# Ranking of key scores: six of eight blocks on VectorE inside the down stage

## The edit

VectorE and the DMA queue go over the batches of the down stage in a loop unrolled by 8 instead of 2. Once eight batches have stored their scores, the block of 128 rows is loaded back, and VectorE ranks it during the next eight batches: one operation between the quantisation and the norm, one between the norm and the key scores, and in the last three of the eight batches further ones behind the key scores. Blocks 0 to 5 are ranked so and kept in SBUF (`G.ranked`); the ranking stage loads and ranks the last two, and turns all eight. The operations of a block are the same as before, and one copy (`begun`) is added.

```diff
@@ down_phase, DMA queue
+                def load_rows(r):
+                    for i in range(2):
+                        sp.wait_ge(S[f"sc_out{i}"], r * (16 * BB // 2) + 16 * BB // 2)
+                        sp.sem_inc(S["sp_waited"], 1)
+                    sp.wait_ge(S["rows_read"], r + 1)
+                    sp.sem_inc(S["sp_waited"], 1)
+                    sp.dma_start(rows[:], G.sc.rearrange("(r b) h t -> r (b h) t", b=BB)[r]).then_inc(S["rows_in"], 16)
+
                 def body(at):
+                    if at.j is not None and at.off == BB + 2:
+                        load_rows(at.j)
...
-                over_batches(sp, body, 3, 3)
+                over_batches(sp, body, 3, 8, unroll=BB)
@@ down_phase, VectorE
+                def begun(r):
+                    dve.wait_ge(S["rows_in"], r * 16 + 16)
+                    v.tensor_copy(row[:], rows[:]).then_inc(S["rows_read"], 1)
+
+                def eight_largest(r, n):
...
+                    steps.apart()
+                    v.max(best[:], work[:] if n else row[:]).then_inc(S["ranked"], 1)
+
+                def struck(r, n):
+                    dve.wait_ge(S["ranked"], ranked(r, 2 * n + 1))
+                    steps.apart()
+                    v.match_replace(work[:], best[:], work[:] if n else row[:], -3e38).then_inc(S["ranked"], 1)
+
+                def kept(r):
...
+                    v.tensor_tensor(keep[:], work[:], row[:], ALU.not_equal).then_inc(S["ranked"], 1)
+                def counted(r):
...
+                    v.tensor_tensor_scan(cum[:], ones[:], keep[:], 0.0, ALU.mult, ALU.add).then_inc(S["ranked"], 1)
+                def placed(r):
...
+                    v.tensor_tensor(cum[:], cum[:], keep[:], ALU.mult).then_inc(S["ranked"], 1)
+                def stored(r):
...
+                    v.tensor_scalar(G.ranked[:, bass.ds(r * T, T)], cum[:], -1.0, None, ALU.add).then_inc(S["ranked"], 1)
+
+                def early(at):
+                    n = at.off - FIRST
+                    if n == 0:
+                        begun(at.j)
+                        eight_largest(at.j, 0)
+                    elif n <= 5:
+                        eight_largest(at.j, n)
+                    elif n == 6:
+                        eight_largest(at.j, 7)
+                    else:
+                        counted(at.j)
+
+                def middle(at):
+                    n = at.off - FIRST
+                    if n <= 5:
+                        struck(at.j, n)
+                    elif n == 6:
+                        struck(at.j, 7)
+                    else:
+                        placed(at.j)
+
+                def late(at):
+                    n = at.off - FIRST
+                    if n == 5:
+                        eight_largest(at.j, 6)
+                    elif n == 6:
+                        kept(at.j)
+                    elif n == 7:
+                        stored(at.j)
+
                 def body(at):
                     residual(at)
                     if at.j is not None or at.off + 2 < NB:
                         quantised(at.plus(2))
+                    if at.j is not None:
+                        early(at)
                     norm3(at)
+                    if at.j is not None:
+                        middle(at)
                     if at.j is not None or at.off > 0:
                         key_scores(at.plus(-1))
+                    if at.j is not None:
+                        late(at)
                     if at.j is not None or at.off + 2 < NB:
                         low(at.plus(2))
-
+                    if at.j is not None and at.off - FIRST == 5:
+                        struck(at.j, 6)
+
+                FIRST = BB + 4
...
-                over_batches(dve, body, 4, 2, [steps])
+                over_batches(dve, body, FIRST, 2, [steps], unroll=BB)
@@ topk_phase
-                sp.dma_start(sc[:], G.sc.rearrange("(r b) h t -> (b h) r t", r=R)).then_inc(S["sc_in"], 16)
+                sp.dma_start(sc[:], G.sc.rearrange("(r b) h t -> (b h) r t", r=R)[:, R - 2:R]).then_inc(S["sc_in"], 16)
...
-                for r0 in range(0, R, 2):
-                    rows = range(r0, min(r0 + 2, R))
+                for rows in (range(R - 2, R),):
...
                 for r in range(R):
-                    pe.wait_ge(S["rank_ready"], r + 1)
+                    if r >= R - 2:
+                        pe.wait_ge(S["rank_ready"], r - R + 3)
+                    ranked = rank[:, r % 2] if r >= R - 2 else G.ranked[:, r * T:(r + 1) * T]
```

More of the change, by code:

```diff
@@ L1300, in down_phase @@
         power = tmp("power", [P, KT])
+        rows = tmp("rows", [P, T])
+        row = tmp("row", [P, T])
+        work = tmp("work", [P, T])
+        best = tmp("best", [P, 8])
+        keep = tmp("keep", [P, T])
+        ones = tmp("ones", [P, T])
+        cum = tmp("cum", [P, T])
         norm = Norm(tmp, 1)
@@ L1311, in down_phase @@
             "part1_ready", "part2_ready", "q_ready", "kw_ready", "sc_ready", "sc_turned", "scT_ready", "h2_out0",
-            "h2_out1", "q_out0", "q_out1", "kv_out0", "kv_out1", "sc_out0", "sc_out1", "dve_step", "dve_waited", "power_ready", "var_ready", "root_ready")}
+            "h2_out1", "q_out0", "q_out1", "kv_out0", "kv_out1", "sc_out0", "sc_out1", "rows_in", "rows_read", "ranked", "sp_waited", "dve_step", "dve_waited", "power_ready", "var_ready", "root_ready")}
+        BB = P // H
+        PER = 2 * (TOPK // 8) + 4
         with nc.Block() as block:
@@ L1555, in key_scores, with ranked @@
                     v.tensor_tensor(kv[:, at.slot, :, 2, :], rest[:], kv[:, at.slot, :, 1, :], ALU.subtract).then_inc(S["part2_ready"], 1)
+                def ranked(r, n):
+                    return r * PER + n
+                def begun(r):
+                    dve.wait_ge(S["rows_in"], r * 16 + 16)
+                    v.tensor_copy(row[:], rows[:]).then_inc(S["rows_read"], 1)
+                def eight_largest(r, n):
+                    if n:
+                        dve.wait_ge(S["ranked"], ranked(r, 2 * n))
+                    else:
+                        dve.wait_ge(S["rows_read"], r + 2)
+                    steps.apart()
+                    v.max(best[:], work[:] if n else row[:]).then_inc(S["ranked"], 1)
@@ new lines, in struck @@
+                def struck(r, n):
[3 more added lines that the diff above has]
+                def kept(r):
+                    dve.wait_ge(S["ranked"], ranked(r, PER - 4))
+                    v.tensor_tensor(keep[:], work[:], row[:], ALU.not_equal).then_inc(S["ranked"], 1)
+                def counted(r):
+                    dve.wait_ge(S["ranked"], ranked(r, PER - 3))
+                    v.tensor_tensor_scan(cum[:], ones[:], keep[:], 0.0, ALU.mult, ALU.add).then_inc(S["ranked"], 1)
@@ new lines, in placed @@
+                def placed(r):
+                    dve.wait_ge(S["ranked"], ranked(r, PER - 2))
+                    v.tensor_tensor(cum[:], cum[:], keep[:], ALU.mult).then_inc(S["ranked"], 1)
+                def stored(r):
+                    dve.wait_ge(S["ranked"], ranked(r, PER - 1))
+                    v.tensor_scalar(G.ranked[:, bass.ds(r * T, T)], cum[:], -1.0, None, ALU.add).then_inc(S["ranked"], 1)
[10 more added lines that the diff above has]
+                        counted(at.j)
@@ L1560, in body @@
                         quantised(at.plus(2))
+                    if at.j is not None:
+                        early(at)
                     norm3(at)
+                    if at.j is not None:
+                        middle(at)
                     if at.j is not None or at.off > 0:
                         key_scores(at.plus(-1))
+                    if at.j is not None:
+                        late(at)
                     if at.j is not None or at.off + 2 < NB:
                         low(at.plus(2))
+                    if at.j is not None and at.off - FIRST == 5:
+                        struck(at.j, 6)
+                FIRST = BB + 4
+                v.memset(ones[:], 1.0).then_inc(S["rows_read"], 1)
                 for n in range(2):
@@ L1580, in tmp @@
             return own.enter_context(nc.sbuf_tensor("t_" + name, shape, dt))
-        sc = tmp("sc", [P, R, T])
+        sc = tmp("sc", [P, 2, T])
         work = tmp("work", [P, 2, T])
@@ L1606, in _ @@
                 dve.wait_ge(S["sc_in"], 16)
-                for r0 in range(0, R, 2):
-                    rows = range(r0, min(r0 + 2, R))
+                for rows in (range(R - 2, R),):
                     for n in range(TOPK // 8):
-                        left = {r: work[:, r % 2] if n else sc[:, r, :] for r in rows}
+                        left = {r: work[:, r % 2] if n else sc[:, r % 2, :] for r in rows}
                         for r in rows:
@@ L1617, in _ @@
                     for r in rows:
-                        steps.behind(v.tensor_tensor(keep[:, r % 2], work[:, r % 2], sc[:, r, :], ALU.not_equal))
```

(6 more changed lines are left out.)

## What the kernel has to compute

```python
h = h + _L0_ffn_ref(_layernorm(h, axis=-1), ...)      # ends with o @ lpbq_dequant(w_down).T
# second attention, x = _layernorm(h):
q = proj(Wq); k = proj(Wk); v = proj(Wv)              # (b, 16 heads, t, 16)
idx_scores = jnp.einsum('bhtd,d->bht', k, w_score)
_, top_idx = jax.lax.top_k(idx_scores, top_k)         # top_k = 64
k_sparse = jnp.take_along_axis(k, idx, axis=2)
v_sparse = jnp.take_along_axis(v, idx, axis=2)
```

## The kernel as it stood

| | before |
|---|---|
| median of 3 runs | 3431.73 us |
| the profiled execution's own time | 3425.55 us |
| its span in the profile | 3423.8 us |
| TensorE matmul busy | 3059.3 us (89%) |
| VectorE busy | 2670.7 us (78%) |
| ScalarE busy | 2056.7 us (60%) |
| GpSimd busy | 613.3 us (18%) |
| mean granted TensorE clock | 0.972 of full speed |

### Its profile

One profiled execution on the slowest core, in us unless ns is written; L12 is line 12 of the kernel. 1 busy time (PEld: TensorE's weight loads), 2 busy tenths in 40 slices (PEclk: granted clock), 3 DMA queues, 4 the chain that ended last, 5 costly groups with the idle time before them and its releaser, 6 DMA issues. The chain is left out here.

```text
span 3423.8 us, 101105 instructions
## 1 busy us (share of the span) xinstructions
PE 3059.3 (89%) x37075; PEld 2414.2 (71%) x37075; DVE 2670.7 (78%) x4820; ACT 2056.7 (60%) x3176; POOL 613.3 (18%) x484
## 2 busy tenths in 40 slices
PE   1899999999899888799979999998199999999998
PEld 1555555555788677687868888887177777777776
DVE  8566666666566799878868888887889989898996
ACT  2888888888455566577744445444045555555554
POOL 3111111111000477600001111111011111111111
PEclk8999999999999999999989999999599999999999
DMA  1011111111677799899967767775123333333331
GB/s 40 29 43 46 46 43 43 43 43 50 216 263 266 272 334 334 296 344 356 359 230 248 243 241 242 245 245 190 65 92 109 109 109 110 110 110 110 110 110 59
DMA packets 174147, 561.03 MB, mean 164 GB/s; under 512 B 20759, under 2 KB 42762, under 8 KB 174090
## 3 DMA queue, kind: packets, MB, share of 16 engines
q1 hardware_dynamic: 174090, 560.27, 46.2%
HBM read 273.82 MB, written 286.26 MB: 164 GB/s over the span
## 5 line engine op out<-in xcount | busy, mean ns | idle before, releaser
L786 ACT ACTIVATE a_e<-a0ps_scores 128x768 f32<-128x768 f32 x512 | 389.2, 817 | 72.8 <-PE a0ps_scores L673 69.4
L1376 PE MATMUL dps_down<-w_downT_hi,d_ohl 128*128 128x256 f16 x1536 | 276.1, 275 | 18.3 <-DVE d_ohl L1520 18.3
L948 PE MATMUL sps_ps<-x_hi,w_upT_hi 128*128 (+1 forms) x768 | 211.1, 275 | 44.2 <-DVE s_largest L1146 39.3
L948 PE MATMUL pps_ps<-x_hi,w_upT_hi 128*128 (+1 forms) x768 | 210.5, 274 | 35.7 <-ACT p_ui L1241 20.7
L2058 DVE RECIPROCAL b_rec<-bps_sums 128x512 f32<-128x512 f32 x64 | 214.9, 3357 | 32.7 <-DVE b_x L518 24.7
L1172 POOL TENSOR_TENSOR s_gs<-s_gi,s_sig 128x1536 int32<-128x1536 int32 x64 | 221.0, 3454 | 92.0 <-DVE s_sig L1152 92.0
L948 PE MATMUL gps<-x_hi,w_gateT_hi 128*128 (+1 forms) x768 | 210.3, 274 | 10.7 <-DVE x_lo L1034 10.7
L688 PE MATMUL a0ps_values<-a_e,a_xv 128*32 128x256 f32 (+1 forms) x4096 | 219.5, 332 | 0.2 <-ACT a_e L786 0.2
L1376 PE MATMUL dps_down<-w_downT_lo,d_ohl 128*128 128x256 f16 x768 | 211.3, 275 | 0.0
L948 PE MATMUL sps_ps<-x_hi,w_upT_lo 128*128 (+1 forms) x768 | 210.6, 274 | 0.0
L948 PE MATMUL sps_ps<-x_lo,w_upT_hi 128*128 (+1 forms) x768 | 210.5, 274 | 0.0
(11 more groups left out here) (282 smaller groups left out, 8684.0 us busy)
## 6 DMA issues: line engine op xcount, KB each, us to landing
gate_dram<-g_gate SPq DMA_DIRECT2D x64, 768.0 KB, 3.6
s_gate<-gate_dram SPq DMA_DIRECT2D x64, 768.0 KB, 5.2
gated_dram<-s_gs SPq DMA_DIRECT2D x64, 768.0 KB, 3.6
p_gs<-gated_dram SPq DMA_DIRECT2D x64, 768.0 KB, 6.7
prod_dram<-p_prod SPq DMA_DIRECT2D x64, 768.0 KB, 5.0
d_prod<-prod_dram SPq DMA_DIRECT2D x64, 768.0 KB, 5.8
kv_dram<-d_kv SPq DMA_DIRECT2D x64, 768.0 KB, 3.7
b_kv<-kv_dram SPq DMA_DIRECT2D x64, 768.0 KB, 4.7
```

The source lines that it names most:

```text
L786: a.activation(e[:, n % 4], psS[:, 2 * pr:2 * pr + 2, 0:384], ACT.Exp, scale=ATT_SCALE).then_inc(S["exp_ready"], 1)
L948: ins = mm(out[:, t], w[:, dh, t * P:(t + 1) * P], x[:, dh, :], start=n == 0, stop=n == 3 * DH - 1)
L1376: ins = mm(psD[:, u, kt, :], ohl[:, u, part, t, cols], w[:, t, :], start=n == 0, stop=n == 3 * FT - 1)
```

## Timing with the edit

Run time went down by 1.1%.

The changed kernel takes 3393.99 us (median of 4 runs, 3391.37 to 3396.68) against 3432.15 us for the kernel before beside it: a ratio of 0.9889, 95% interval 0.9872 to 0.9906, 38.2 us less. The profiled execution took 3395.86 us, its span is 3394.1 us.

What follows compares the result with a forecast made beforehand. VectorE alone was taken to pace the ranking stage, gapless TensorE the down stage. From 3431.7 us, minus 43.9 for ranking pairs, minus 1 for the load, plus 8 for TensorE's waits, came 3394.8, say 3395 us; range 3384 to 3410 us.

Steps and rivals of the forecast that it cites:

- The ranking stage gives back three pairs of blocks, 43.9 us.: Ranking stage: VectorE alone sets the pace, 14.63 us a pair; three of four pairs leave, so 43.9 us go.
- The load of a quarter of the scores: Ranking stage: loading only a quarter of the scores may land about 1 us sooner.
- The work fits beside TensorE in the down stage, at 8 us in all.: Down stage: about 1.1 us added per batch barely fits VectorE's 1.45 us idle; TensorE's waits cost 8 us over six rounds.
- The second operation falls partly into the wait behind the norm.: Down stage, VectorE: each batch's second added ranking operation is partly absorbed by idle time behind the norm.
- The slack between VectorE's key scores and TensorE's turn of them: Down stage: key scores end at 2009.53, TensorE turns them at 2009.99, leaving only 0.46 us of slack.
- the wait of 0.3 us for ScalarE: Down stage: VectorE's 0.33 us of waiting for ScalarE takes the rest of the added work.
- TensorE waits in the last three of each eight batches, 1.3 us in all.: Down stage: extra operations run some 0.9 us beyond the gaps by the sixth batch; with semaphore steps, 1.3 us per eight.
- The strong way to the other side: Down stage: VectorE's fixed order fills no gap, 1.1 us a batch costs 53 us, kernel 3441 us; chance of slower 0.03.
- The sum: Whole kernel: 3431.7 less 43.9 for ranking pairs, less 1 for the load, plus 8 for the down stage, say 3395 us.

## Afterwards

### Why the prediction was right, and which steps of it were not

- **The ranking stage gives back three pairs of blocks, 43.9 us.** Right. It is the main cause of the outcome: the stage in which VectorE alone set the pace went from 66.5 to 19.9 us, 46.6 us less, against 38.2 us for the whole kernel (3432.15 to 3393.99 us). The pairs started 14.63 us apart before, three of four are gone, and the turns of the six finished blocks hid behind the last pair. The load of a quarter of the scores was put at 1 us and saved 2.8: VectorE's wait for it fell from 5.4 to 2.6 us.
- **The work fits beside TensorE in the down stage, at 8 us in all.** Right in size. 61 batches went from 595.8 to 603.9 us, 8.1 us more; of the 41 us that VectorE is busier there (531.3 to 572.5 us) four fifths cost nothing. With the ranking of the six blocks left out and only their load and copy kept, the 61 batches took 595.8 us again and the stage 650.9 us, as before (650.6). So the ranking work costs this, and not the loop unrolled by 8 or the extra load. (The kernel's time was 0.9869 of the time before instead of 0.9889, but the intervals of the two overlap; the stage's length is what shows it.)
- **The second operation falls partly into the wait behind the norm.** This step failed. The second operation of a batch is the strike, which marks the eight largest as taken. It stood behind VectorE's wait for its own norm, so 0.24 us of idle time stayed ahead of it, and the key scores came 0.40 us later (from the end of the norm to the next operation 0.66 us instead of 0.26). The slack between VectorE's key scores and TensorE's turn of them was smaller than it was read, too: from the end of the scores to TensorE's weight load there were 0.35 us in one batch and 0.17 in another, not the 0.46 us to its first matmul, and about 0.12 us of that is the hand-over itself. Nor did every batch have the wait of 0.3 us for ScalarE that the forecast counted on: 40 of 61 had. With the strike moved ahead of the wait for the norm, it filled that wait, and eight batches took 78.5 us; with it moved behind the sum of the scores, where VectorE used to wait for ScalarE, 78.2 us, within 0.1 us of the kernel before, and the kernel took 0.9858 of the time before.
- **TensorE waits in the last three of each eight batches, 1.3 us in all.** Right in the main. Eight batches took 1.4 us more than before, and 1.1 of it stands behind the last three: 0.8 us in the two batches behind the one with four ranking operations, with a wait of 0.81 us, and 0.3 in the next two, with a wait of 0.51. The other 0.3 us, in waits of 0.25 us of which half is made up for in the next batch, were not forecast; they follow from the step above. With one of the eight rounds left out, so that no batch holds four operations, eight batches still took 79.0 us: 0.5 of the 1.4 us belonged to it.
- **The strong way to the other side, VectorE setting the pace with all of its added work, 53 us.** It did not come about. A batch took 0.17 us more than TensorE's 9.77 us, not 1.1, and VectorE's added busy time was 0.86 us a batch (41.2 us over 48).
- **The sum**, 3431.7 - 43.9 - 1 + 8 = 3395, met 3394.0. That it met to 1 us is luck: the down stage shows 6.1 us and not 8.1 because its end happened to run faster, the load saved 1.8 us more than forecast, and the stages that are the same in all the kernels scatter by 9 us from profile to profile.

What stays open: in the changed kernel the late hand-over of the scores and VectorE's nearly full sequence go together, and each move of the strike eased both. The run meant to part them put one more copy of 0.28 us in each batch into a wait that had 0.25 us left. It made the down stage 20 us longer instead of 1 to 3 or 10, of which 13.9 came by another mechanism (below); outside the five batches that this one hit, a batch took 0.11 us more.

### What to carry to other kernels

Work moved from a stage where one engine works alone into a loop where it has idle time was paid here at the hand-overs, not by its busy time: read each wait of the receiving loop, and try the moved operation inside one, ahead of the wait instruction and not only behind it. The strike ahead of the wait brought eight batches from 79.5 to 78.5 us. It depends on the operation, though: behind the same wait, a copy of 0.28 us delayed the key scores by only 0.07 us, where the strike delayed them by 0.40. Price the stage that loses the work by its period, and look for the receiving loop's cost at the tightest hand-over behind the new operation. Ranking work that cost 8 us with its strike ahead of the key scores cost 0.5 us with the strike behind their sum (6 x 0.09 us, by the eight batches of 78.2 us).

### What the runs showed of the hardware that was not expected

**A loop's body can grow too long by little.** With one more wait and one more copy a batch in a loop of eight batches on VectorE, the engine idled 2.4 us at the start of each pass, five times; its instruction queue moved 50 packets and 0.41 MB instead of 25 and 0.20, about 0.04 MB for each of the five returns. The kernel with one such copy of 0.28 us a batch took 3411.6 us where the changed kernel takes 3394.0; the five batches with the stall hold 13.9 us of it. The Trainium skill, page "Runtime: NRT & Kernel Launch", section "Instruction fetch mechanics", says that a taken branch to instructions outside the two pages held must fetch them before going on; by that rule, the trace agrees, with 2.4 us for each return. The changed kernel, unrolled by 8 as well, shows no such idle time. That the longer body is the reason is argued from the packets; no run varied its length alone.

**The end of the down stage depends on when TensorE's clock falls.** The eight q matmuls of the last but one batch, from the timelines of the kernel before, the kernel with six blocks not ranked, and the kernel with the strike behind the sum:

```profile
2381.14 3.39 PE L1394 MATMUL dps_q<-d_xT,wqT 128*128 128x256 f32 x8
```

```profile
2386.13 3.62 PE L1414 MATMUL dps_q<-d_xT,wqT 128*128 128x256 f32 x8
```

```profile
2382.96 1.89 PE L1414 MATMUL dps_q<-d_xT,wqT 128*128 128x256 f32 x8
```

TensorE runs them right after its wait for the last but one scores, 3.4 us in all three and in the changed kernel. In the first two they ran at or near the lower of its two clock levels (1.2 and 2.4 GHz): the granted clock was 0.54 of full speed from 2381.0 to 2384.4 us before, and 0.50 from 2386.1 to 2389.6 us in the second. In the third it was 1.00, and in the changed kernel as well (eight matmuls in 1.89 us). From the last but one turn of scores to the last there were 9.3 us with the clock up, 11.0 us before, and 12.2 us in the second, whose next matmuls were slow too. So 1.7 to 2.9 us come and go between kernels whose code is the same there.
